# A six-stage transformer block: row statistics computed ahead of the first stage, new slots for routing and for the gathers of the expert stages

## The diff under test

The third part of x is loaded by SyncE's queue and the statistics and reciprocal deviations of 48 tiles are computed by VectorE before the first stage. The last 16 tiles get theirs from VectorE in the first eight turns, their deviations in turns 12 to 15. GpSimd's two-pass statistics are gone. In the first chunk of an expert stage the routing of a batch takes longer lags and starts every 8 slots, not 9. The four gathers of a batch are put into four successive slots, the first of them six slots ahead of the addition, where all four stood in the slot five ahead. Twelve transposes, not 16, keep TensorE warm before the first chunk.

```diff
+KNOWN = 3
-                for i in range(2):
+                for i in range(KNOWN):
                     sp.dma_start(k.x[:, X_PART * i:X_PART * (i + 1), :], ...)
...
-                dve.wait_ge(k.x_in[0], 16)
-                for t in range(X_PART):
-                    last = nc.vector.bn_stats(k.stats[:, t, :], k.x[:, t, :])
+                for i in range(KNOWN):
+                    dve.wait_ge(k.x_in[i], 16)
+                    for t in range(X_PART * i, X_PART * (i + 1)):
+                        last = nc.vector.bn_stats(k.stats[:, t, :], k.x[:, t, :])
                 link(last)
-                k.norms[0].columns(dve, chain, 0, X_PART)
+                k.norms[0].columns(dve, chain, 0, X_PART * KNOWN)
...
-                    for i in range(4):
-                        pool.wait_ge(k.x_in[2 + i // 2], 16)
-                        two_pass_stats(k, pool, 2 * X_PART + 8 * i, half, off_mean, sum_step, late_stats)
-                        pool.wait_ge(late_stats, 2 * (i + 1))
                     group_bias(k, pool, bias_step)
...
-                    for b in range(24):
+                    for b in range(BATCHES - 8):
                         turn(b, b % 2)
-                        if b % 8 < PIECES:
-                            ...
-                            norm.piece(dve, chain, lo, hi, b % 8)
+                        if b < X_PART // TILES:
+                            for t in range(TILES):
+                                last = stats_of(k, X_PART // TILES * KNOWN + b, t)
+                            ...
+                        if 0 <= b - 12 < PIECES:
+                            norm.piece(dve, chain, X_PART * KNOWN, X_TILES, b - 12)
...
-ROUTE_STEP = (9, 5, 5, 5, 5, 5, 9)
+ROUTE_STEP = (8, 5, 5, 5, 5, 5, 9)
+FIRST_LAGS = {"norm": 0, "transpose": 2, "router": 4, "mask": 5, "count": 7, "assign": 8, "hot0": 11, "hot1": 12,
+              "send0": 14, "send1": 15}
 ROUTE_LAGS = {"norm": 0, "transpose": 1, "router": 2, "mask": 3, "count": 4, "assign": 5, "hot0": 8, "hot1": 9,
               "send0": 10, "send1": 11}
-GATHER_LEAD = 5
-WARM = 16
+GATHER_LEAD = 6
+WARM = 12
...
-                    for what, lag in ROUTE_LAGS.items():
+                    for what, lag in (ROUTE_LAGS if c.n else FIRST_LAGS).items():
...
-                        work[first + i * gap_of - GATHER_LEAD]["gather"] = b
+                        for place in range(TILES * TOP_K):
+                            work[first + i * gap_of - GATHER_LEAD + place][f"gather{place}"] = b
```

More of the change, by code:

```diff
@@ L46 @@
 NEWTON = 3
-SUM_STEPS = 19
 PIECES = 1 + NEWTON
@@ L153, in _ @@
                 act.dma_start(k.b2[:, :], d["b2"]).then_inc(k.b_in, 16)
-                for i in range(2, 4):
+                for i in range(KNOWN, 4):
                     act.dma_start(k.x[:, X_PART * i:X_PART * (i + 1), :], xv[:, X_PART * i:X_PART * (i + 1), :]).then_inc(k.x_in[i], 16)
@@ L301, in weights_less_last_row @@
     pool.wait_ge(done, 2)
[L304 to L325, removed]
 def ffn_stage(k, name, d, first=False):
@@ L355, in ffn_stage @@
         last_row = k.sb("wv_last_row", [P, INNER]) if first else None
[L356 to L359, removed]
         with nc.Block() as block:
@@ L417, in add_bias @@
                     last.then_inc(stat.sem, 1)
[L419 to L422, removed]
                 def turn(b, s, more=4):
@@ L432, in turn @@
                     add_bias(b)
-                if first:
-                    dve.wait_ge(k.x_in[1], 16)
                 for b in range(3):
                     normalise(0, b, b % 2)
-                    if first:
-                        raw = raw_stats(X_PART + 6 * b, 6 if b < 2 else 4)
                     split_rest(0, b, b % 2)
@@ L443, in _ @@
                 if first:
-                    raw.then_inc(late, 1)
                     dve.wait_ge(k.b_in, 32)
                     nc.vector.tensor_scalar(k.b2_half[:, :], k.b2[:, :], 0.5, None, ALU.mult).then_inc(late, 1)
-                    dve.wait_ge(late, 2)
-                    for b in range(24):
+                    dve.wait_ge(late, 1)
+                    dve.wait_ge(k.x_in[KNOWN], 16)
+                    for b in range(BATCHES - 8):
                         turn(b, b % 2)
-                        if b % 8 < PIECES:
[L451 to L455, removed]
-                            norm.piece(dve, chain, lo, hi, b % 8)
+                        if b < X_PART // TILES:
+                            for t in range(TILES):
+                                last = stats_of(k, X_PART // TILES * KNOWN + b, t)
+                            if b == X_PART // TILES - 1:
+                                last.then_inc(late, 1)
+                                dve.wait_ge(late, 2)
+                        if 0 <= b - 12 < PIECES:
+                            norm.piece(dve, chain, X_PART * KNOWN, X_TILES, b - 12)
                 else:
@@ L1558, in last_units, with gather_rows @@
             return c.n * EXPERTS + EXPERTS - 2, c.n * EXPERTS + EXPERTS - 1
[L1560 to L1566, removed]
+        def gather_rows(b, places=range(TILES * TOP_K)):
+            for place in places:
+                t, h = place // TOP_K, place % TOP_K
+                i = b * TILES + t
+                nc.gpsimd.indirect_dma_start(landed[:, b % LANDED, t, h, :], None, k.rows_out,
+                                             bass.IndirectOffsetOnAxis(take_at[:, i, h:h + 1], 0),
+                                             bounds_check=ROWS - 1, oob_is_err=False).then_inc(gathered[b % LANDED], 16)
         def add_rows(b, link, done):
@@ L1664, in _ @@
                             first_choice(work["assign"])
[L1665 to L1668, removed]
+                        for place in range(TILES * TOP_K):
+                            if f"gather{place}" in work:
+                                b = work[f"gather{place}"]
+                                if place == 0 and b == plan[c.n - 1].batches[0]:
+                                    rows_kept(plan[c.n - 1])
+                                if place == 0 and b >= LANDED:
+                                    pool.wait_ge(combined, b - LANDED + 1)
+                                gather_rows(b, [place])
                 for b in plan[-2].batches:
```

## What the kernel has to compute

```python
x = x + 0.5 * ffn(layernorm(x))      # binarised weights, GELU, hidden 512
x = x + gau(layernorm(x), ...)       # gated attention in groups of 32
x = x + 0.5 * ffn(layernorm(x))      # the same weights again
x = x + 0.5 * moe(layernorm(x), ...) # 8 experts, top 2, 76 rows per batch and expert
x = x + lin(layernorm(x), ...)       # linear attention, 16 heads
x = x + 0.5 * moe(layernorm(x), ...)

def layernorm(x, eps=1e-5):
    mu = mean(x, -1); var = mean((x - mu) ** 2, -1)
    return (x - mu) * rsqrt(var + eps)
```

## The kernel as it stood

| what | us |
|---|---|
| median of 3 runs (2448.54 to 2448.84) | 2448.83 |
| the profiled execution's own time | 2450.35 |
| its span in the profile | 2448.3 |
| TensorE busy | 2282.4 (93%) |
| VectorE busy | 1600.3 (65%) |
| ScalarE busy | 1289.4 (53%) |
| GpSimd busy | 773.4 (32%) |

### Its profile

One profiled execution on the slowest core, in us unless ns is written; L12 is line 12 of the kernel. 1 busy time (PEld: TensorE's weight loads), 2 busy tenths in 40 slices (PEclk: granted clock), 3 DMA queues, 4 the chain that ended last, 5 costly groups with the idle time before them and its releaser, 6 DMA issues.

```text
span 2448.3 us, 46634 instructions
## 1 busy us (share of the span) xinstructions
PE 2282.4 (93%) x14634; PEld 1816.9 (74%) x14634; DVE 1600.3 (65%) x5069; ACT 1289.4 (53%) x2670; POOL 773.4 (32%) x896
## 2 busy tenths in 40 slices
PE   5989998988999999889999999999998889999994
PEld 4978887977777777667777777777776776777774
DVE  8867776867667776446655656565656766767653
ACT  4755545744444544356566666666653544444442
POOL 6602220035546765320000000000001455766644
PEclk9999999999999999899999999999999999999997
DMA  7040000000111111100000000000000001111122
GB/s 257 0 164 0 0 0 1 0 6 23 27 29 40 42 38 41 45 20 0 0 0 0 0 0 0 0 0 0 0 0 1 16 24 33 47 46 49 48 59 54
DMA packets 71019, 68.04 MB, mean 28 GB/s; under 512 B 9712, under 2 KB 58352, under 8 KB 70512
## 3 DMA queue, kind: packets, MB, share of 16 engines
q1 hardware_dynamic: 61360, 47.62, 6.2%
q0 software_dynamic: 8192, 16.79, 3.1%
q10 hardware_dynamic: 1344, 2.16, 0.3%
HBM read 32.47 MB, written 34.08 MB: 27 GB/s over the span
## 4 chain that ended last, share of the span: by engine, by line
PE 47%; DVE 4%; issue 3%; ACT 1%; POOL 1%; another core or an unknown queue 1%; DMA 0%; DVEq 0%; ACTq 0%; POOLq 0%; SPq 0%
PE moe_bank L1745 6%; PE lin_bank L1117 5%; PE lin_bank L1043 5%; PE lin_bank L1051 5%; PE lin_bank L1070 4%; PE lin_bank L1062 4%; PE moe_bank L1731 4%; PE moe_bank L1735 4%; PE lin_bank L1093 4%; PE lin_bank L1109 2%; PE moe_bank L1719 2%; PE lin_bank L1080 1%; DVE moe_hot L1910 1%; DVE moe_act L1920 0%
## 5 line engine op out<-in xcount | busy, mean ns | idle before, releaser
L1809 ACT ACTIVATE moe_fc<-moe_bank,all_b_fc 128x380 f32<-128x380 f32 (+2 forms) x512 | 262.2, 513 | 332.8 <-PE moe_bank L1731 287.5
L1920 DVE SCALAR_TENSOR_TENSOR moe_act<-moe_bank,all_b_moe_gate,moe_fc 128x380 f32<-128x380 f32 (+2 forms) x512 | 270.1, 531 | 192.2 <-PE moe_bank L1735 109.7
L1731 PE MATMUL moe_bank<-moe_rowsT,all_w_fc 128*128 128x380 f32 (+2 forms) x1024 | 357.3, 431 | 18.5 <-ACT moe_fc L1809 15.3
L1735 PE MATMUL moe_bank<-moe_rowsT,all_w_gate 128*128 128x380 f32 (+2 forms) x1024 | 351.7, 425 | 11.7 <-DVE moe_act L1920 9.2
L1745 PEld LDWEIGHTS moe_bank<-all_w_proj,moe_act 128*128 128x128 f32 x2688 | 323.2, 196 | 12.4 <-ACT moe_act L1816 1.8
L1745 PE MATMUL moe_bank<-all_w_proj,moe_act 128*128 128x128 f32 x2688 | 330.8, 280 | 1.4 <-ACT moe_act L1816 1.4
L1564 POOL DMA_INDIRECT all_landed<-rows_out,all_take_at x256 | 273.5, 1068 | 154.1 <-issue 119.9
L1735 PEld LDWEIGHTS moe_bank<-moe_rowsT,all_w_gate 128*128 128x128 f32 x1024 | 188.2, 192 | 100.1 <-DVE moe_act L1920 10.3
L1280 POOL COPY lin_xn_ones<-lin_xn 128x254 f32<-128x254 f32 x32 | 12.7, 398 | 744.4 <-PE lin_bank L1051 744.0
L1642 POOL TENSOR_SCALAR moe_hot<-all_slot_ids,moe_slot 128x608 bf16<-128x608 f32 x120 | 218.7, 1826 | 86.7 <-issue 52.9
L1816 ACT ACTIVATE moe_act<-moe_act 128x760 f32<-128x760 f32 (+2 forms) x256 | 181.4, 709 | 103.0 <-DVE moe_act L1920 93.8
(11 more groups left out here) (190 smaller groups left out, 4482.8 us busy)
## 6 DMA issues: line engine op xcount, KB each, us to landing
rows_out<-moe_expert_out SPq DMA_DIRECT2D x80, 128.0 KB
rows_out<-all_zeros SPq DMA_DIRECT2D x1, 9728.0 KB, 28.5
rows_out<-moe_expert_out SPq DMA_DIRECT2D x80, 62.0 KB
all_landed<-rows_out,all_take_at POOLq DMA_INDIRECT x256
out<-all_x SPq DMA_DIRECT2D x5, 640.0 KB
rows_out<-moe_expert_out SPq DMA_DIRECT2D x48, 64.0 KB
all_w_fc<-in_w_fc SPq DMA_DIRECT2D x1, 2048.0 KB, 10.1
all_w_gate<-in_w_gate SPq DMA_DIRECT2D x1, 2048.0 KB, 14.0
```

Source lines behind the costliest of these rows:

```text
L1731: nc.tensor.matmul(bank[FC + j % 2][:, 0:c.width], k.w_fc[:, e, j * P:(j + 1) * P], rowsT[:, c.n % 2, e, 0:c.width], start=True, stop=True ...
L1735: nc.tensor.matmul(bank[GATE + j % 2][:, 0:c.width], k.w_gate[:, e, j * P:(j + 1) * P], rowsT[:, c.n % 2, e, 0:c.width], start=True, stop= ...
L1809: nc.scalar.activation(fc[:, j, 0:c.width], bank[FC + j % 2][:, 0:c.width], ACT.Identity, bias=k.b_fc[:, e * MC + j:e * MC + j + 1]).then_ ...
L1920: nc.vector.scalar_tensor_tensor(act_in[:, i % 2, j, 0:c.width], bank[GATE + j % 2][:, 0:c.width], k.b_moe_gate[:, e * MC + j:e * MC + j + ...
```

## On the chip

The edit hardly moved the run time (+0.5%).

| | before | changed |
|---|---|---|
| median, us (8 runs each) | 2449.09 (2447.4 to 2452.32) | 2462.47 (2459.37 to 2463.89) |
| profiled execution, its span | 2450.35, 2448.3 | 2460.0, 2458.2 |
| VectorE / GpSimd busy | 1600.3 / 773.4 | 1589.2 / 721.0 |

The ratio is 1.005 with a 95% interval of 1.0039 to 1.0061: the changed kernel is half a per cent slower, 13 us by the medians and 10 us between the two profiled executions.

The account below looks back on a forecast made before the run. It took the first and third feed-forward stages as paced by TensorE where nothing disturbs them. Sum: 2448.8 - 9 (start and first stage) - 7 (expert stages) + 1 = about 2434 us, 8 times in 10 between 2426 and 2444 us.

Parts of the forecast that it names:

- The stage shrinks by about 16 us: First feed-forward stage: deleting GpSimd's two-pass statistics, which stretch VectorE operations, saves about 16 us of a 19.0 us difference.
- I take 7 us: Start: 32 more statistics on VectorE ahead of the first stage, 6.2 us if x's third part has landed, taken as 7.
- 3.5 us saved in each of the two stages: Expert stages, first chunk: two-slot lags cut TensorE's waits for mask (2.7 us) and normalised rows (2.4 us); 7 us together.
- Splitting the gathers moves only chunks 1 and 2 ... I count zero: Expert stages: one-hot work starts earlier, some gathers land later and may hold VectorE; zero, give or take 3 us.
- TensorE's clock stays low: First feed-forward stage, first turns: a low TensorE clock eats most of the stage's gain; part of the slower case.
- Four warm-up transposes less, under 1 us: TensorE's warm-up before the first chunk: four transposes fewer are worth under 1 us.
- The strongest way to slower: Late third part (start 10 us), low early clock, gathers holding VectorE 3 us in four chunks: near 2455 us; slower 0.07.

## Review

### Why the prediction was wrong

The forecast was 2434 us, 15 us faster; the time is 2462 us, 13 us slower than before. The main cause is the new lags of the first chunk: they put the assignment of a batch (the place of each of its rows) into the slot in which the next batch is normalised. By the traces this made the first chunks of the two expert stages 5.1 and 3.5 us longer. With the assignment one slot sooner, and nothing else altered, the kernel took 2446.3 us, 16 us less. The second cause is one gather per expert stage that got behind GpSimd's one-hot rows (the matrices by which TensorE picks an expert's rows); with that one moved alone it took 2452.4 us, 10 us less.

- **"The stage shrinks by about 16 us", because GpSimd's statistics stretch VectorE's operations.** The size and the cause came out: the first feed-forward stage fell from 137.2 to 120.6 us, and the stretched pairs of normalisations (3.13 us and more) are back to 0.6 us, but for one. The Trainium skill has the mechanism (page "SBUF — State Buffer", section "Who interferes with whom"): VectorE and GpSimd share a port pair, and of two operations that need it the one issued second stands still for the whole instruction of the other. The trace agrees: the pair that is left takes 2.56 us beside a GpSimd operation of 2.35 us that began 0.13 us sooner. What the prediction does not name is the clock: before, TensorE also fell to 1.2 GHz behind its waits for VectorE, with 0.95 granted over the stage, and now 1.00; 5% of 137.2 us is about 7 of the 16.6 us.
- **"I take 7 us" for the dearer start.** The mechanism was right and the term mis-sized: it cost 10.7 us. VectorE's statistics were 6.4 us of it; the rest is mostly waiting, 2.30 and 2.21 us for the second and third part of x. The prediction had the landing of the third part as a condition and left it out of the sum. With the new loads and statistics alone the kernel took 2447.1 us beside 2450.3, a gain of 3 us and not 9; in that trace a stretch at the low clock cost another 1.7 us of the stage.
- **"3.5 us saved in each of the two stages", since the new lags give every consumer two slots.** This is the step that failed. The waits that it read off, 5.1 us for mask and normalised rows, did go. But it looked at the distance between a producer and its consumer and not at what else then stands in the same slot. With a step of 8 and an assignment 8 slots behind the normalisation, VectorE does a normalisation and an assignment between two products: 2.4 us from one product to the next. TensorE can be only two products ahead, since each of its two PSUM banks for these results waits for the product of two before, so it stands (4.4 us in the first of the two chunks). On GpSimd the same slot holds the split of the next batch (2.4 us) ahead of the one-hot rows, which delays the other end of the chain (2.5 us of waits on VectorE). Moving the assignment undoes both, so their shares are not separated; by TensorE's waits the product's is the larger (4.4 us fell to 0.3, that for the one-hot rows from 1.2 to 0.7). The chunks grew from 44.3 and 44.1 us to 49.4 and 47.6 us. With the old lags back the kernel took 2452.5 us, 10 us less, though the waits for mask and rows returned in full. The waits that the prediction counted were real: with the long lags and the assignment one slot sooner the two chunks took 43.7 and 42.2 us, 0.6 and 1.9 us less than before. So by the traces the idea was worth some 2.5 us, not 7, and the shared slot turned it into a loss of 8.5 us.
- **"Splitting the gathers moves only chunks 1 and 2 ... I count zero", give or take 3 us.** The place was right, the size not. The second chunks gained 1.4 and 0.4 us, of which 0.9 and 0.2 us went again when the gathers were put back. In the third, the fourth gather of one batch fell behind 3.6 us of one-hot work, 11.8 us behind the third gather instead of 1.9 us; its rows came 1.8 us late and TensorE idled 2.0 and 2.1 us. The chunks of five lost 2.3 and 3.4 us. With the gathers back in one slot the kernel took 2454.4 us, 8 us less.
- **"TensorE's clock stays low" in the first turns, in the way to slower.** It was put at the wrong place: in the first stage only the first dozen or so matmuls were slow (twelve in 2.77 us, the next twelve in 1.47 us). It did fall behind the 2.10 us of idle time in the third chunk of the second expert stage (granted 0.72 over 6 us) and not behind the 2.04 us of the first, and that stage lost 1.1 us more. The Trainium skill (page "TensorE: Matmul & The Clock Gate", section "HAM oscillation — how this bites in real kernels") reckons half of the time at the low clock as lost. Here 28% of 6 us is 1.7 us, and the trace agrees within 0.6 us. With the assignment one slot sooner the clock fell in the first expert stage and not in the second; the same chunks were then 2.0 us longer in the one and 1.6 us shorter in the other.
- **Four warm-up transposes less, under 1 us.** Nothing is seen of it: with 16 of them again the kernel took 2463.8 us (four runs, 2460.9 to 2464.7) beside 2462.5. The prediction calls them "worth" under 1 us, and its sum adds them as a cost.

The strongest way to slower named 2455 us and had a start of 10 us and the late gathers in it, both of which came, but not the shared slot.

Not settled: the sizes by traces and by medians differ. Between the kernels before and after, the two traces differ by 10 us, the medians by 13. Undoing a part saves, by medians and by traces, 10.0 and 9.1 us (old lags), 8.0 and 5.4 us (old gathers), 16.1 and 11.1 us (assignment sooner), 10.1 and 5.1 us (one gather). Single executions of one kernel lie up to 8.5 us apart here, and each trace is one execution; that of the changed kernel took 2460.0 us, 2.5 us less than its median. Why the clock fell in the first chunk of the first expert stage with the new lags (some 1.7 us, also with the assignment one slot sooner) is open. A kernel with both repairs, the assignment one slot sooner and the one gather moved, was not run.

### What to carry to other kernels

In a software pipeline with fixed slots, a longer lag is not only more slack: list for each engine what every slot then holds, and above all what a lag equal to the step makes meet. Where TensorE could run only two buffers ahead, as here, a slot with a normalisation and a whole assignment on VectorE cost more than the one-slot waits that it removed.

An engine's program order is a queue: before spreading a burst of cheap issues over slots, look at which blocking item each of them will stand behind, and issue ahead of it.

### What was not expected of the hardware

A stretch at the low clock beside the same idle time can be of different length. In linear attention TensorE idles 4.2 us at the same place in both kernels; in the windows around it the granted clock was 0.83 over 10 us before and 0.66 after (the lines below, before and changed). Four of the eight traces have a short stretch there and four a long one, the same four have a long one again near 1790 us, and with the short ones the stage took 819.7 to 822.7 us, with the long ones 823.6 to 823.9 us. So up to 4 us of a difference between two single traces of this kernel may be this alone.

```profile
1192.00:1202.00 10.00, 9.59 (x43) 6.75 (x44) 7.54 (x23) 4.21 (x7) 0.00 (x0) 0.83 0.00 1
```

```profile
1188.00:1198.00 10.00, 7.20 (x30) 5.53 (x31) 6.60 (x23) 2.62 (x5) 0.00 (x0) 0.66 0.00 1
```

The three loads of x at the start, 1 MB each, set VectorE free at 9.59, 15.09 and 20.48 us, over 5 us apart, so that 3.2 us of statistics per part cannot cover them.
